# Cross-attention and routed experts on one core: the order of the work in the attention rounds and at the handover to the expert tiles

**Trace summary.** How to read it: one execution, slowest core, us unless ns; L and a number is a source line. 1 busy time by engine, 2 the same in 40 slices (tenths; PEclk the granted TensorE clock), 3 DMA queues, 4 the chain that set the end, 5 groups by cost and what they waited for, 6 DMA issues and landing times.

```text
span 435.7 us, 7132 instructions
## 1 busy us (share of the span) xinstructions
PE 372.8 (86%) x1984; PEld 279.5 (64%) x1985; DVE 231.4 (53%) x512; ACT 189.0 (43%) x314; POOL 124.7 (29%) x214
## 2 busy tenths in 40 slices
PE   2979999763009999999899999999999999999990
PEld 2335444441007788888687888888888888888870
DVE  2227777756840277547975135663951873665120
ACT  1124334434621276257863126734752852673120
POOL 2313454454132123130404303133133140431301
PEclk9989889965558999999999999999999999999996
DMA  7977879712019467638898104872772775200201
GB/s 256 364 237 246 303 256 392 241 51 57 0 41 407 180 186 273 214 68 289 306 350 275 36 12 103 287 265 48 270 260 94 227 230 197 48 24 6 48 0 16
DMA packets 17554, 78.01 MB, mean 179 GB/s; under 512 B 3618, under 2 KB 4770, under 8 KB 10372
## 3 DMA queue, kind: packets, MB, share of 16 engines
q1 hardware_dynamic: 11060, 66.79, 43.3%
q0 software_dynamic: 4720, 7.78, 9.0%
q10 hardware_dynamic: 1760, 3.28, 2.3%
HBM read 71.20 MB, written 7.54 MB: 181 GB/s over the span
## 4 chain that ended last, share of the span: by engine, by line
PE 64%; DMA 9%; DVE 8%; issue 7%; POOL 6%; ACT 2%; DVEq 1%; POOLq 1%; ACTq 0%
PE scp L459 19%; PE turnB L439 17%; PE turnA L439 17%; DMA xg<-xn_d,gidx 5%; DMA ent_next<-lists_d 3%; PE kvp L446 3%; PE kvp L308 3%; PE scp L426 2%; POOL lists_d L968 1%; DVE w13l L785 1%; DVE x L749 1%; DVE bn L752 1%; POOL rs L948 1%; PE turnA L294 1%; PE turnA L364 1%
## 5 line engine op out<-in xcount | busy, mean ns | idle before, releaser
L785 DVE TENSOR_TENSOR w13l<-stage,w13h 128x1024 fp32r<-128x1024 f32 x64 | 75.8, 1218 | 3.9 <-ACT w13h L562 3.3
L562 ACT ACTIVATE w13h<-stage 128x1024 fp32r<-128x1024 f32 x64 | 64.5, 1053 | 0.1
L439 PE MATMUL turnA<-w13h,xTh 128*128 128x512 f32 x128 | 51.4, 401 | 1.6 <-DVE xTl L868 1.6
L439 PE MATMUL turnB<-w13h,xTh 128*128 128x512 f32 x128 | 51.9, 405 | 0.0
L459 PE MATMUL scp<-w2h,hTh 128*128 128x512 f32 x128 | 51.8, 404 | 0.0
L439 PE MATMUL turnA<-w13l,xTh 128*128 128x512 f32 x128 | 51.1, 399 | 0.0
L439 PE MATMUL turnA<-w13h,xTl 128*128 128x512 f32 x128 | 51.0, 398 | 0.0
L439 PE MATMUL turnB<-w13l,xTh 128*128 128x512 f32 x128 | 50.5, 395 | 0.0
L439 PE MATMUL turnB<-w13h,xTl 128*128 128x512 f32 x128 | 50.5, 395 | 0.0
L459 PE MATMUL scp<-w2l,hTh 128*128 128x512 f32 x128 | 50.2, 392 | 0.0
L459 PE MATMUL scp<-w2h,hTl 128*128 128x512 f32 x128 | 49.8, 389 | 0.0
(11 more groups left out here) (162 smaller groups left out, 612.7 us busy)
## 6 DMA issues: line engine op xcount, KB each, us to landing
stage<-in_w_dram SPq DMA_DIRECT2D x48, 1024.0 KB, 5.0
ctx_t<-in_ctx_dram SPq DMA_DIRECT2D x8, 1444.0 KB, 8.8
x_t<-in_x_dram SPq DMA_DIRECT2D x8, 200.0 KB
xT_t<-in_xT_dram SPq DMA_DIRECT2D x8, 200.0 KB, 9.6
out_dram<-x ACTq DMA_DIRECT2D x8, 200.0 KB
xn_d<-xn ACTq DMA_DIRECT2D x8, 200.0 KB
stage<-in_wout_dram SPq DMA_DIRECT2D x1, 1024.0 KB, 11.7
ent_next<-lists_d POOLq DMA_DIRECT2D x17, 1.0 KB, 2.0
```

Source lines behind the costliest of these rows:

```text
L439: mm = pe.matmul(region, xp[:, c, :], wp[:, q, c, :], start=(c == 0 and i == 0), stop=(c == HC - 1 and i == 2))
L562: act.activation(dst, src, ACT.Copy).then_inc(S["w_hi"], 1)
L785: dve.tensor_tensor(lo, raw, hi.bitcast(F32), ALU.subtract).then_inc(S["w_lo"], 1)
```

**Timings so far.**

| stretch | length | PE busy | DVE busy | ACT busy | POOL busy | clock | GB/s |
|---|---|---|---|---|---|---|---|
| 36 to 47 | 11.0 | 10.54 | 9.25 | 4.71 | 3.82 | 1.00 | 267 |
| 47 to 106, rounds | 59.0 | 45.94 | 41.06 | 21.27 | 28.71 | 0.80 | 218 |
| 106 to 112, end of routing | 6.0 | 0.48 | 4.97 | 6.00 | 3.19 | 0.50 | 35 |
| 112 to 129, handover | 17.0 | 0.59 | 10.86 | 6.92 | 3.67 | 0.50 | 16 |
| 129 to 146.4, first tile | 17.4 | 15.58 | 3.09 | 3.17 | 2.27 | 0.86 | 373 |
| 206 to 435.7, later tiles | 229.7 | 215.95 | 117.06 | 107.30 | 59.66 | 0.98 | 148 |

**Task.**

```python
def reference(x, ctx, mask, g_xattn, g_ffn, Wq, bq, Wk, bk, Wv, bv, Wout, bout, router_w, w13, w2):
    # attention
    q, k, v = layernorm(x) @ Wq + bq, ctx @ Wk + bk, ctx @ Wv + bv      # D = 32
    s = einsum('bqd,bkd->bqk', q, k) / sqrt(512)
    s = (s - mean(s)) / (std(s, ddof=1) + 1e-8)                         # over the 722 keys
    attn = softmax(s + where(mask, -1e-32, 0.0))
    x = x + tanh(g_xattn[0]) * (tile(attn @ v, 16) @ Wout + bout)
    # experts: E = 8, H = 512, I = 1024, two of eight
    n = layernorm(x)
    probs = softmax(n @ router_w.T)
    w, idx = top_k(probs, 2);  w = w / (w.sum() + 1e-6)
    gate, up = split(n @ w13[e]);  y[e] = (silu(gate) * up) @ w2[e]     # for each e
    return x + tanh(g_ffn[0]) * sum(w * y[idx])
```

**Patch.** Rounds. GpSimd finishes sigma in one chain of four steps (`finish_sigma` of VectorE is gone), keeps the running count `taken`, and its scatters stand behind sigma and no longer wait for those of the sequence before. VectorE compares the indices without a cast and in one instruction, makes the weights of a sequence one round later, and takes the statistics of x ahead of the query. ScalarE copies the heads and the query first and stores x2, normalises and takes the exponential of the logits last. TensorE has two more waits. `ltop` has two buffers.

Handover. ScalarE signs off before its first weight splits. VectorE makes the last sequence's weights behind the tile numbers, signs off, waits for the landing of all list scatters, splits six units, then `x_lo` of tile 0, then the other four. GpSimd reads the list of tile 0 from row 0 without loading its number.

```diff
--- before.py
+++ after.py
@@ -140,11 +140,10 @@
         bn2 = sb(a, "bn2", [SQ, 6])
         ln2 = sb(a, "ln2", [SQ, 2])
         rs2 = sb(a, "rs2", [SQ, 3])
-        ltop = sb(a, "ltop", [SQ, 8])
+        ltop = [sb(a, f"ltop{i}", [SQ, 8]) for i in range(2)]
         e8 = sb(a, "e8", [SQ, 8])
         e8s = sb(a, "e8s", [SQ, 1])
         pidx = sb(a, "pidx", [SQ, 8], U32)
-        idxf = sb(a, "idxf", [SQ, 2])
         hot = sb(a, "hot", [SQ, 2, E])
         both = sb(a, "both", [SQ, E])
         taken = sb(a, "taken", [SQ, NB + 1, E])
@@ -181,10 +180,10 @@
         ident_made ones_made inv_made sel_made zero_made iotas_made empty_made mask_made emask_made tanh_done tokens_set
         wmean_done wqr_made wraw_zero wsum_done wraw_set wsum_made wsum_turned wsumT_copied wrw_done pick_made wx9_made
         ln1_stat ln1_aggr rstd1 q_done q_scaled q_fixed q_turned qT_copied
-        proj_done kv_copied v_turned v_made vsum_set scores_done sstat s_aggr sig_root sig_sum sig_rec sig_ready exp_done
+        proj_done kv_copied v_turned v_made vsum_set scores_done sstat s_aggr sig_ready exp_done
         prob_turned probT_copied head_done head_copied low_done gs_made lg_made out_done x2_ready
         ln2_stat ln2_aggr rstd2 nmean2 nlmax_done xn2_ready lexp_done
-        lmax_done pidx_done idx_cast hot_made both_made taken_made rank_done hr_done place_made
+        lmax_done pidx_done hot_made both_made taken_made rank_done hr_done place_made
         wgt_sum wgt_eps wgt_rec weight_made
         pool_w pool_held
         cnt_done cnt_int cnt_shift nt_f nt_ready cum_done ncum_copied past_made tilerow_done tiles_ready first_ready
@@ -338,6 +337,8 @@
                 pe.wait_ge(S["v_made"], b + 1)
                 pe.wait_ge(S["vsum_set"], b + 1)
                 pe.wait_ge(S["q_fixed"], 2 * min(b + 3, NB))
+                if b >= 1:
+                    pe.wait_ge(S["lg_made"], b)
                 for j in range(KJ):
                     for half in range(2):
                         mm = pe.matmul(hd[half * VW:(half + 1) * VW, :], vn[b % 2][:, 2 * j + half, :], probT[:, half * KJ + j, :],
@@ -354,6 +355,8 @@
                 pe.wait_ge(S["head_copied"], b + 1)
                 pe.matmul(l9, headT[:], wx9[:], start=True, stop=True).then_inc(S["low_done"], 1)
                 pe.wait_ge(S["v_made"], min(b + 2, NB))
+                if b >= 1:
+                    pe.wait_ge(S["x2_ready"], b)
                 pe.matmul(outp[0:SQ, :], headT[:], wsum[:], start=True, stop=True).then_inc(S["out_done"], 1)
 
             def sum_weights():
@@ -522,11 +525,15 @@
                 act.wait_ge(S["xn2_ready"], b + 1)
                 act.dma_start(xn2_d[b * SQ:(b + 1) * SQ, :], xn2[b % 2][:]).then_inc(S[f"xn2_put{b % 2}"], 16)
 
+            def store_x2(b):
+                act.wait_ge(S["x2_ready"], b + 1)
+                act.dma_start(out[b], x2[b % 2][:]).then_inc(S[f"out_put{b % 2}"], 16)
+
             def logit_exp(b):
                 act.wait_ge(S["nlmax_done"], b + 1)
                 if b >= 1:
                     act.wait_ge(S["weight_made"], b)
-                act.activation(e8[:], ltop[:], ACT.Exp, bias=rs2[:, 2:3], scale=rs2[:, 0:1], accum_out=e8s[:]
+                act.activation(e8[:], ltop[b % 2][:], ACT.Exp, bias=rs2[:, 2:3], scale=rs2[:, 0:1], accum_out=e8s[:]
                                ).then_inc(S["lexp_done"], 1)
 
             def copy_head(b):
@@ -564,26 +571,22 @@
             for i in ROUNDS:
                 if live(i - 1):
                     softmax_exp(i - 1)
-                if live(i - 2):
-                    act.wait_ge(S["x2_ready"], i - 1)
-                    act.dma_start(out[i - 2], x2[i % 2][:]).then_inc(S[f"out_put{i % 2}"], 16)
                 if live(i):
                     copy_kv(i)
                 if live(i - 1):
                     copy_probT(i - 1)
-                if live(i - 2):
-                    normalise2(i - 2)
-                    logit_exp(i - 2)
-                if live(i - 1):
                     copy_head(i - 1)
                 if live(i + 1):
                     copy_qT(i + 1)
                 if i == 0:
                     wsum_steps()
-                if i == NB + 1:
-                    for unit in range(0, 2 * NQ):
-                        split_hi(0, unit, None)
+                if live(i - 2):
+                    store_x2(i - 2)
+                    normalise2(i - 2)
+                    logit_exp(i - 2)
             act.drain().then_inc(S["attn_done"], 1)
+            for unit in range(0, 2 * NQ):
+                split_hi(0, unit, None)
 
 
             def x_hi(t):
@@ -699,16 +702,6 @@
                 dve.wait_ge(S["sstat"], 2 * (b + 1))
                 dve.bn_aggr(lns[:], bns[:].rearrange("p a b -> p (a b)")).then_inc(S["s_aggr"], 1)
 
-            def finish_sigma(b):
-                dve.wait_ge(S["sig_root"], b + 1)
-                if b >= 1:
-                    dve.wait_ge(S["exp_done"], b)
-                dve.tensor_scalar(sig[:, 3:4], sig[:, 0:1], (SK / (SK - 1)) ** 0.5, SIGMA_EPS, ALU.mult, ALU.add).then_inc(S["sig_sum"], 1)
-                dve.wait_ge(S["sig_sum"], b + 1)
-                dve.reciprocal(sig[:, 1:2], sig[:, 3:4]).then_inc(S["sig_rec"], 1)
-                dve.wait_ge(S["sig_rec"], b + 1)
-                dve.tensor_scalar(sig[:, 2:3], lns[:, 0:1], sig[:, 1:2], -1.0, ALU.mult, ALU.mult).then_inc(S["sig_ready"], 1)
-
             def raw_logits(b):
                 dve.wait_ge(S["low_done"], b + 1)
                 if b >= 1:
@@ -720,26 +713,22 @@
 
             def choose(b):
                 dve.wait_ge(S["lg_made"], b + 1)
-                if b >= 1:
-                    dve.wait_ge(S["lexp_done"], b)
-                    dve.wait_ge(S["nlmax_done"], b)
-                dve.max(ltop[:], lg[b % 2][:]).then_inc(S["lmax_done"], 1)
+                if b >= 2:
+                    dve.wait_ge(S["lexp_done"], b - 1)
+                    dve.wait_ge(S["nlmax_done"], b - 1)
+                dve.max(ltop[b % 2][:], lg[b % 2][:]).then_inc(S["lmax_done"], 1)
                 dve.wait_ge(S["lmax_done"], b + 1)
-                dve.max_index(pidx[:], ltop[:], lg[b % 2][:]).then_inc(S["pidx_done"], 1)
+                dve.max_index(pidx[:], ltop[b % 2][:], lg[b % 2][:]).then_inc(S["pidx_done"], 1)
                 dve.wait_ge(S["pidx_done"], b + 1)
-                dve.tensor_copy(idxf[:], pidx[:, 0:2]).then_inc(S["idx_cast"], 1)
-                dve.wait_ge(S["idx_cast"], b + 1)
                 if b == 0:
                     dve.wait_ge(S["iotas_made"], 1)
-                for k in range(2):
-                    dve.tensor_scalar(hot[:, k, :], e_num[:], idxf[:, k:k + 1], None, ALU.is_equal).then_inc(S["hot_made"], 1)
-                dve.wait_ge(S["hot_made"], 2 * (b + 1))
+                dve.tensor_tensor(hot[:], e_num[:].unsqueeze(1).to_broadcast([SQ, 2, E]),
+                                  pidx[:, 0:2].unsqueeze(2).to_broadcast([SQ, 2, E]), ALU.is_equal).then_inc(S["hot_made"], 1)
+                dve.wait_ge(S["hot_made"], b + 1)
                 if b >= 1:
                     dve.wait_ge(S["rank_done"], b)
+                    dve.wait_ge(S["taken_made"], b + 1)
                 dve.tensor_tensor(both[:], hot[:, 0, :], hot[:, 1, :], ALU.add).then_inc(S["both_made"], 1)
-                dve.wait_ge(S["both_made"], b + 1)
-                dve.wait_ge(S["taken_made"], b + 1)
-                dve.tensor_tensor(taken[:, b + 1, :], taken[:, b, :], both[:], ALU.add).then_inc(S["taken_made"], 1)
 
             def add_attention(b):
                 dve.wait_ge(S["out_done"], b + 1)
@@ -807,11 +796,15 @@
                 if live(i - 2):
                     choose(i - 2)
                     add_attention(i - 2)
+                if live(i - 3) and i <= NB + 1:
+                    make_weights(i - 3)
+                if live(i + 2) and i >= 1:
+                    ln1_stats(i + 2)
                 if live(i + 1):
                     fix_query(i + 1)
                 if live(i):
                     make_values(i)
-                if live(i + 2):
+                if live(i + 2) and i < 1:
                     ln1_stats(i + 2)
                 if live(i):
                     score_stats(i)
@@ -819,14 +812,8 @@
                     wsum_steps()
                 if live(i - 2):
                     make_places(i - 2)
-                    make_weights(i - 2)
                 if live(i - 1):
                     raw_logits(i - 1)
-                if live(i):
-                    finish_sigma(i)
-                if i == NB + 1:
-                    for unit in range(0, 2):
-                        split_lo(0, unit)
 
             dve.wait_ge(S["cnt_done"], 1)
             dve.wait_ge(S["iotas_made"], 1)
@@ -849,10 +836,12 @@
             dve.wait_ge(S["tilerow_done"], 1)
             dve.scalar_tensor_tensor(out=tile_row[:], in0=t_num[0:1, :], scalar=float(P), in1=scp[0:1, 0:TILES],
```

(47 more changed lines are left out.)

**Outcome.** The kernel now needs 4.0% less time.

The changed kernel takes 420.25 us (median of 4 runs, 419.11 to 422.66) against 438.26 us before on the same chip (436.67 to 439.89): a ratio of 0.9596, 95% interval 0.9535 to 0.9657, or 18.0 us less. The profiled execution has a span of 419.7 us (435.7 before). The forecast was 424.5 us, range 418.5 to 431.

What follows compares the result with a forecast made beforehand. A ring of waits held the attention rounds, where TensorE's own round should then bound; TensorE bounds the rest after the handover. 438.8 less 6.5 (rounds) and 8 (handover) is 424.3 us; 424.5 was said, range 418.5 to 431.

Steps and rivals of the forecast that it cites:

- GpSimd's scatters ahead of sigma set the round: Attention rounds: a ring of waits holds the 9.05 us round; two list scatters ahead of sigma delay its root 2.5 us.
- VectorE loses about 1 us of small steps: Attention rounds: the change takes about 1 us of small steps from VectorE.
- the rounds shorten by 1 us each, 6 to 7 in all: Attention rounds: TensorE's own round then bounds, 8 us allowed; six intervals shorten some 1 us each, about 6 to 7 us.
- the fetch stands behind VectorE's splits; 8 us earlier: Handover: the first tile's fetch, freed from six splits, waits only for the last scatter's landing, about 8 us earlier.
- the six splits fit under the list read and the gather: Handover: VectorE's six splits, 6.9 us, fit under the list read and the gather.
- four units behind x_lo come in time: First expert tile: splits 6 to 9 behind x_lo take about 7 us, under the first three quarters of the tile.
- The strongest way to the other side: Experts: later weight loads stall every single-tile expert some 3 us; with 9 us rounds 446 us; slower given 0.02.

**Why the prediction was right, and where its reasons were wrong.**

The time (420.25 us measured, 424.5 forecast, 418.5 to 431 as range) and the direction were right, and so was the split into two gains, one in the attention rounds and one at the handover to the expert tiles. The terms were mis-sized in opposite ways: 6.5 us were forecast for the rounds and 12.1 measured, 8 for the handover and 5.5 measured. That the sum came within 4.3 us is in part luck, as the two misses work against each other, and the cause named for the larger term was a part of it only.

**Main cause of the outcome.** 18.0 us are gained. With the rounds reordered and the handover left as before the kernel took 425.73 us, 12.1 us less than the kernel before on the same chip, and the new handover is worth 5.5 more (the rest, some 0.5 us, is how much the kernel before differed between the two chips). Of the rounds' part, two moves together carry all: the kernel before with only the list scatters behind sigma on GpSimd, and with ScalarE's copies ahead of its store of x2 and its second norm, took 426.01 us (11.9 us less). ScalarE's order is the larger of the two. The scatters moved alone gave 3.7 us (434.07 us), and ScalarE's order on top of them 8.1; the change with ScalarE's order put back took 426.41 us, 6.2 us more, and the change with only the scatters put back ahead of sigma 422.92 us, 2.7 more. In the kernel before ScalarE copied the heads behind the second norm, and TensorE waited for them in five rounds, 4.2 us in all; with the scatters moved alone it was 3.5 us, with ScalarE's old order put back into the change 5.0, with 1.55 us in the first round that has scatters, and in the changed kernel and in the one with the two moves no such wait is left. ScalarE's order alone in the kernel before was not run, and how the rest of the 12 us divides between other waits and the clock stays open.

**Step "GpSimd's scatters ahead of sigma set the round": a part of the mechanism.** The prediction read that sigma's root began 2.5 us after the statistics and gave the scatters as the reason. The trace shows the scatters there, but they end at 72.7, 1.2 us behind the end of the statistics (71.5); the other 1.1 us up to the root (73.8) are the next norm, which queued behind them. It took the removal of the scatters from that place as the gain, and counted ScalarE's order as a side matter. With the scatters put back ahead of sigma the changed kernel lost only 2.7 us, and moved alone they gave 3.7. The question that was not asked is what the scatters, 2.4 us a round, hold up in their new place.

**Step "VectorE loses about 1 us of small steps": no gain.** With none of those steps shortened the rounds gave 11.9 us instead of 12.1.

**Step "the rounds shorten by 1 us each, 6 to 7 in all": too small.** TensorE's round was allowed 8 us; undisturbed it took 7.3, with TensorE busy 22.10 of 22.10 us at the granted clock 1.00 (2.4 GHz). The estimate from busy time was 7.3 us, and that it met the mark is luck in part: it divided 46 us by 6.3 rounds, while 59 us at 9.05 us a round are 6.5 rounds, which makes 7.0; and single rounds of the kernel before at the clock 1.00 had 7.3 to 8.5 us of busy time. The old rounds had also cost clock: in a round of before in which the granted clock of a stretch of 4 us was 0.57, the projection took 3.46 us, and after the change the six projections from 38 to 78 us take 2.64 each. Part of the gain is lost again: up to the fifth x2 and the two behind it the rounds take 9.0, 9.8 and 8.8 us while the weights of the first expert are read and, from 82 us on, at the clock 0.50 (1.2 GHz). With eight buffers of x, so that x2 waits for no store, the late rounds took 7.2 to 8.0 us and the kernel 419.47, not clearly less; what else holds them was not settled.

**Step "the fetch stands behind VectorE's splits; 8 us earlier": right mechanism, smaller.** The fetch of the first tile now follows the landing of the last scatter. That landing came 10.3 us behind the last x2, where 10.5 was forecast for it and for the fetch at once, but the fetch came at 12.6: from the landing (103.43) to the fetch (105.68) 2.2 us pass, of which 1.4 are GpSimd's drain. This term was put at nothing, although the trace of before shows 1.6 us from the end of the splits (118.4) to the fetch (120.0). So the fetch came 5.9 us earlier and not 8. Another 1.4 us were gained behind it, where none were forecast: in the kernel before, the index step took 0.65 and the gather 2.19 us beside VectorE's splits of w2, and after the change 0.29 and 1.14 us. From the last x2 to the first expert matmul 7.3 us are saved in the trace; by the times of the two kernels it is 5.5 us, and their intervals do not exclude 7.3.

**Steps "the six splits fit under the list read and the gather" and "four units behind x_lo come in time": right.** The splits end at 110.4, the turned rows start at 112.7, `x_lo` waits for ScalarE alone, and TensorE is busy 17.37 of the first 17.40 us of the first tile. The gather, which the prediction feared would be slowed by the splits, took 1.14 us. The strongest way to the other side, stalls of the single-tile experts from later weight loads, did not happen: the first expert matmul is 15.65 us earlier and the end 16.0.

**The await of the scatters' landing is worth nothing in the time.** Without it the kernel took 419.84 us. What it protects is real and small: beside the splits the last two scatters took 1.54 and 1.97 us instead of 0.99, and the first matmul came 1.2 us later behind the last x2. The Trainium skill, in "SBUF — State Buffer", section "Who interferes with whom", states that a VectorE instruction with two inputs in SBUF contends with a GpSimd instruction that reads SBUF; a split has two such inputs and a scatter reads its indices from there, and these two scatters agree with that. How much it costs differs from one instruction to the next: the gather of the changed kernel, issued beside a split of the same size, took 1.14 us, against 1.09 without one, and the gather beside the splits of w2 2.19.

**What to carry to other kernels.**

When a slow step is moved out of the way on one engine, follow what it now stands ahead of and which engine's order turns that into a wait: here the scatters moved alone gave 4 us, and together with ScalarE's new order 12. An engine's copy that the full engine waits for goes ahead of work that waits for a third engine. The busy time of the engine that will be full sizes the bound of the new round only roughly, here 7.3 to 8.5 us for 7.3; take it from single rounds, with the granted clock of each beside it. When a wait is moved, count what stands between its end and the work behind it, here 2.2 us. Put the sign-off that others wait for ahead of work that nobody waits for yet.

**What the runs showed of the hardware.**

- A scatter (an indirect DMA of GpSimd) took 0.99 us, and 1.54 and 1.97 us while VectorE ran 128x1024 subtractions with both inputs in SBUF. The gather of the first tile took 1.09 us beside nothing, 1.14 beside a 128x1024 subtraction and 2.19 beside 128x2048 ones.
- A store of 200 KB from ScalarE's queue, issued at 66.75 us while the 6 MB of weights were being read, let x2 of two rounds later start only at 79.45 us, 12.7 us on.
- In the run in which a late load of x left TensorE busy only 2.5 of the 4 us from 62 to 66, its granted clock was still 1.00 there, and 0.58 and 0.57 in the two stretches of 4 us from 66 to 74 us; the projection there took 4.23 instead of 2.64 us.
- From the landing of the last scatter to the issue of the next DMA by GpSimd, 2.2 us passed, 1.4 of them in its drain.
